# Half-size expert tiles spread among the full ones, and the weight splitting taken off GpSimd

## The diff under test

The 35 tiles from the fifth on come in turns of four full tiles and one half tile, where before the seven half tiles stood last. The routing table's columns are permuted to match. The tile loop is written out where a hardware loop held 24 steps. For these 35 tiles the weights are split by other engines: both roundings on ScalarE, both remainders on VectorE, none on GpSimd. ScalarE's list of a step now begins with the rounding of w2 of tile t+1, which waits for the down product of tile t-1 (it reads the buffer that is overwritten). VectorE's list has w1's remainder of tile t+2 behind the rows of tile t+2, and w2's remainder of tile t+1 after it.

```diff
@@ -67,12 +67,14 @@
     MAXT = NB * T // ET
     EARLY = 4
     NFU, NU = NF - EARLY, NT - EARLY
+    FULLS, TURN = 4, 5
     HB, LB = 2, 4
     CH = 128
     HALF, QV = C + C // 2, C + C // 2 + E // 2
     INFO = 8
     ROW = INFO + C + CL
     assert T == P and N == 512 and 2 * CL == P and NT > 2 * LB and EARLY == LB
+    assert NU == TURN * (E - 1) and NFU == FULLS * (E - 1)
     seen = N * (NG - 1)
     assert 2 * seen >= E * 3 * ET and seen >= (E - 1) * ET
 
@@ -312,7 +314,7 @@
             router_psum router_centred router_in std_ready prior_ready picked_ready base_ready tokens_ready place_psum gap_ready egap_ready slots_ready scattered
             counts_psum pad_tile_ready pads_ready pads_stored seen first_ready counted table_ready
             b1_in b1_psum b1_ready b1_stored
-            w_high w_low w2_split e_xT_psum x_high x_low e_up_psum e_hid e_hid_low e_down_psum
+            w_high w_low w2_high w2_split e_xT_psum x_high x_low e_up_psum e_hid e_hid_low e_down_psum
             e_picked e_y e_added
             d_wkv d_tok d_b d_c d_r d_qk d_v d_route d_init d_table d_exp d_pick d_w2
             p_a p_b p_c p_r p_qk p_count p_tok p_init""".split()
@@ -382,13 +384,7 @@
         def expert_steps(engine, step, first):
 
 
-            for j in range(first, LB):
-                step((j // LB, j % LB))
-            whole = (NF - 2) // LB
-            with engine.Fori(1, whole) as i:
-                for u in range(LB):
-                    step((i, u))
-            for j in range(whole * LB, NT + 1):
+            for j in range(first, NT + 1):
                 step((j // LB, j % LB))
 
         def shift(t, d):
@@ -418,6 +414,11 @@
         def at_least(t, n):
             return not isinstance(t[0], int) or number(t) >= n
 
+        def split_late(t):
+
+
+            return at_least(t, EARLY)
+
         def last_round(i):
             return isinstance(i, int) and i == NG + 2
 
@@ -431,8 +432,16 @@
 
             return 2 if at_least(t, 1) else 0
 
+        def is_short(j):
+
+
+            return j >= EARLY and (j - EARLY) % TURN >= FULLS
+
+        def shorts_before(j):
+            return max(j - EARLY, 0) // TURN
+
         def subtiles(t):
-            return ES if not isinstance(t[0], int) or number(t) < NF else ES // 2
+            return ES // 2 if is_short(number(t)) else ES
 
         def rows_of(t):
             return subtiles(t) * P
@@ -441,9 +450,16 @@
 
 
             j = number(t) + d + 1
-            if not isinstance(t[0], int):
-                return 16 * ES * j
-            return 16 * (ES * min(j, NF) + ES // 2 * max(j - NF, 0))
+            return 16 * (ES * j - ES // 2 * shorts_before(j))
+
+        def in_turn(ap):
+
+
+            slots = ap.rearrange("p (k r) -> p k r", r=TURN)
+            return slots[:, :, 0:FULLS], slots[:, :, FULLS]
+
+        def by_kind(ap):
+            return ap[:, 0:NFU].rearrange("p (k r) -> p k r", r=FULLS), ap[:, NFU:NU]
 
         def chunked(w, ap):
 
@@ -1270,6 +1286,12 @@
                 if at_least(t, HB):
                     act.wait_ge(S["e_up_psum"], FM * (number(t) - HB + 1))
                 nc.scalar.activation(w1_hi[b][:, :, :], w1_raw[b][:, :, :], ACT.Copy).then_inc(S["w_high"], 1)
+
+            def e_second_high(t):
+                b = t[1] % HB
+                act.wait_ge(e_w2[b], uses(t) * 16)
+                act.wait_ge(S["e_down_psum"], number(t) - HB + 1)
+                nc.scalar.activation(w2_hl[b][:, :, 0:C], w2_raw[b][:, :, :], ACT.Copy).then_inc(S["w2_high"], 1)
 
             def e_rows(t):
                 b = t[1] % HB
@@ -1409,6 +1431,8 @@
             e_rows(early(4))
 
             def e_step(t):
+                if shift(t, 1):
+                    e_second_high(shift(t, 1))
                 if shift(t, 2):
                     e_weights(shift(t, 2))
                 if shift(t, 1):
@@ -1542,7 +1566,7 @@
             rounds(pool, round_)
 
             def e_step(t):
-                if shift(t, 2):
+                if shift(t, 2) and not split_late(shift(t, 2)):
                     e_weights(shift(t, 2))
                 if shift(t, -1):
                     e_add(shift(t, -1))
@@ -1941,6 +1965,19 @@
                     dve.wait_ge(S["e_down_psum"], number(t) - HB + 1)
                 w2_chain.link(nc.vector.tensor_copy(w2_hl[b][:, :, 0:C], w2_raw[b][:, :, :]))
                 w2_chain.end()
+                nc.vector.tensor_tensor(w2_hl[b][:, :, C:2 * C], w2_raw[b][:, :, :], w2_hl[b][:, :, 0:C].bitcast(F32),
+                                        ALU.subtract).then_inc(S["w2_split"], 1)
+
+            def e_first_low(t):
+                b = t[1] % HB
+                dve.wait_ge(S["w_high"], splits(t))
+                dve.wait_ge(S["e_up_psum"], FM * (number(t) - HB + 1))
+                nc.vector.tensor_tensor(w1_lo[b][:, :, :], w1_raw[b][:, :, :], w1_hi[b][:, :, :].bitcast(F32),
+                                        ALU.subtract).then_inc(S["w_low"], 1)
+
+            def e_second_low(t):
+                b = t[1] % HB
+                dve.wait_ge(S["w2_high"], number(t) - EARLY + 1)
                 nc.vector.tensor_tensor(w2_hl[b][:, :, C:2 * C], w2_raw[b][:, :, :], w2_hl[b][:, :, 0:C].bitcast(F32),
                                         ALU.subtract).then_inc(S["w2_split"], 1)
 
@@ -2145,14 +2182,17 @@
             link(nc.vector.tensor_tensor(off_f[:, :], off_f[:, :], ok_f[:, :], ALU.mult))
             for n, tiles in ((0, 3.0), (1, 1.0)):
                 nc.vector.tensor_scalar(begun[:, n, :], exp_f[:, :], most[:, n:n + 1], tiles * ET, ALU.is_equal, ALU.mult)
-            nc.vector.tensor_scalar(expert_of[:, EARLY:NT], exp_f[:, :], float(E - 1), None, ALU.min)
+            for slots, kind in zip(in_turn(expert_of[:, EARLY:NT]), by_kind(exp_f)):
+                nc.vector.tensor_scalar(slots, kind, float(E - 1), None, ALU.min)
             link(nc.vector.scalar_tensor_tensor(off_f[:, :], exp_f[:, :], float(REGION), off_f[:, :],
                                                 ALU.mult, ALU.add))
             nc.vector.tensor_copy(tile_exp[:, EARLY:NT], expert_of[0:1, EARLY:NT])
             link(nc.vector.tensor_tensor(off_f[:, :], off_f[:, :], base_f[:, :], ALU.add))
             for n in range(2):
                 link(nc.vector.tensor_tensor(off_f[:, :], off_f[:, :], begun[:, n, :], ALU.add))
-            link(nc.vector.tensor_copy(tile_row[:, EARLY:NT], off_f[0:1, :]))
+            for slots, kind in zip(in_turn(tile_row[:, EARLY:NT]), by_kind(off_f[0:1, :])):
+                last = nc.vector.tensor_copy(slots, kind)
+            link(last)
             dve.sem_inc(S["table_ready"], 1)
             table.end()
             e_result(early(1))
@@ -2162,8 +2202,12 @@
                     e_low(shift(t, 1))
                 if shift(t, 2):
                     e_rows(shift(t, 2))
-                if shift(t, 1):
+                if shift(t, 2):
+                    e_first_low(shift(t, 2))
+                if shift(t, 1) and not split_late(shift(t, 1)):
                     e_weights(shift(t, 1))
+                if shift(t, 1) and split_late(shift(t, 1)):
+                    e_second_low(shift(t, 1))
                 if shift(t, 0):
                     if at_least(t, EARLY):
                         e_pick(t)
```

## The program it belongs to

```python
def _L1_ffn_ref(x, router_w, w1, b1, w2, b2):
    E, C, F, K = (8, 192, 768, 2)
    B, T, Cc = x.shape
    flat = x.reshape(-1, Cc)
    logits = flat @ router_w.T
    probs = jax.nn.softmax(logits.astype(jnp.float32), axis=-1)
    top_w, top_i = jax.lax.top_k(probs, K)
    top_w = (top_w / top_w.sum(-1, keepdims=True)).astype(x.dtype)
    out = jnp.zeros_like(flat)
    for e in range(E):
        w_e = jnp.sum(top_w * (top_i == e), axis=-1)[:, None]
        h = jax.nn.gelu(flat @ w1[e] + b1[e], approximate=False)
        out = out + w_e * (h @ w2[e] + b2[e])
    return out.reshape(B, T, Cc)
```

## Baseline

| what | value |
| --- | --- |
| median of three runs | 1707.38 us |
| profiled execution, its own time | 1710.83 us |
| its span in the profile | 1709.0 us |
| TensorE busy, matmuls | 1505.4 us (88%) |
| VectorE busy | 1387.8 us (81%) |
| ScalarE busy | 1170.3 us (68%) |
| GpSimd busy | 731.6 us (43%) |
| 1400 to 1500 us: TensorE, VectorE, ScalarE, GpSimd busy | 100.00, 97.08, 66.10, 73.51 us |
| 1600 to 1709 us: the same | 84.80, 92.06, 51.48, 74.30 us |

### One profiled run, no edit

One profiled execution on the slowest core, in us unless ns is written; L12 is line 12 of the kernel. 1 busy time (PEld: TensorE's weight loads), 2 busy tenths in 40 slices (PEclk: granted clock), 3 DMA queues, 4 the chain that ended last, 5 costly groups with the idle time before them and its releaser, 6 DMA issues. The chain is left out here.

```text
span 1709.0 us, 33178 instructions
## 1 busy us (share of the span) xinstructions
PE 1505.4 (88%) x10617; PEld 1215.3 (71%) x10617; DVE 1387.8 (81%) x2892; ACT 1170.3 (68%) x3256; POOL 731.6 (43%) x742
## 2 busy tenths in 40 slices
PE   4488998898898898898989898678999999999976
PEld 3366677676676676676667576557888999999976
DVE  5788688788788788788788764458899999998897
ACT  2357787887887886886887876675566666666643
POOL 1121132332332332431431331334677777777775
PEclk8799899999999999999999979769999999999988
DMA  4000011111011010110110100245766766677662
GB/s 125 28 29 29 10 54 38 36 53 37 35 53 37 35 53 28 44 53 28 44 53 10 45 27 10 74 153 167 181 169 165 171 163 168 164 169 169 151 153 62
DMA packets 116556, 139.70 MB, mean 82 GB/s; under 512 B 20881, under 2 KB 95362, under 8 KB 116482
## 3 DMA queue, kind: packets, MB, share of 16 engines
q1 hardware_dynamic: 87120, 107.30, 20.4%
q0 software_dynamic: 26592, 29.92, 9.2%
q10 hardware_dynamic: 2770, 1.56, 0.3%
HBM read 91.36 MB, written 42.44 MB: 78 GB/s over the span
## 5 line engine op out<-in xcount | busy, mean ns | idle before, releaser
L1520 POOL DMA_INDIRECT out<-ey,etoken x142 | 252.9, 1781 | 133.3 <-DMA out<-ey,etoken 67.1
L1246 ACT ACTIVATE probs<-ps,nmax 128x128 f32<-128x128 f32 x768 | 271.7, 407 | 21.6 <-DVE nmax L1804 21.4
L989 PE MATMUL ps<-w_hl,h_hi 128*128 128x384 f32 x852 | 250.1, 364 | 7.5 <-DVE ey L1990 7.0
L1292 ACT ACTIVATE h_full<-ps,eb 128x512 f32<-128x512 f32 (+1 forms) x234 | 158.2, 676 | 139.5 <-PE ps L974 139.3
L991 PE MATMUL ps<-w_hl,h_lo 128*128 128x192 f32 x852 | 214.3, 252 | 0.0
L1804 DVE TENSOR_REDUCE nmax<-ps 128x6 f32<-128x768 f32 x128 | 120.4, 951 | 94.9 <-PE ps L893 92.7
L1246 ACT ACTIVATION_READ_ACCUMULATOR probs<-ps,nmax 128x1 f32 x768 | 189.7, 247 | 0.0
L1951 DVE TENSOR_TENSOR h_lo<-h_full,h_hi 128x512 fp32r<-128x512 f32 (+1 forms) x234 | 162.0, 754 | 7.8 <-ACT h_hi L1293 7.6
L989 PEld LDWEIGHTS ps<-w_hl,h_hi 128*128 128x128 f32 x852 | 161.4, 189 | 8.4 <-issue 6.0
L1510 POOL TENSOR_TENSOR w_lo<-w_raw,w_hi 128x1536 fp32r<-128x1536 f32 x38 | 152.3, 4008 | 30.0 <-ACT w_hi L1272 30.0
L991 PEld LDWEIGHTS ps<-w_hl,h_lo 128*128 128x128 f32 x852 | 164.0, 193 | 0.0
(11 more groups left out here) (334 smaller groups left out, 3619.8 us busy)
## 6 DMA issues: line engine op xcount, KB each, us to landing
w_raw<-in_L_ffn_w SPq DMA_DIRECT2D x38, 576.0 KB, 4.8
ex<-expert_rows_in SPq DMA_DIRECT2D x32, 528.0 KB, 5.4
w_raw<-in_L_ffn_w SPq DMA_DIRECT2D x38, 384.0 KB
w_raw<-in_L_ffn_w SPq DMA_DIRECT2D x76, 192.0 KB
xt<-in_x SPq DMA_DIRECT2D x16, 768.0 KB, 4.5
hA_kept<-hA SPq DMA_DIRECT2D x16, 384.0 KB, 2.6
out<-resC SPq DMA_DIRECT2D x16, 384.0 KB, 2.6
expert_rows_in<-xt SPq DMA_DIRECT2D x9, 528.0 KB, 5.3
```

What stands on the lines that cost most here:

```text
L989: nc.tensor.matmul(ps[:, 4 + s, 0:2 * C], h_hi[b][:, m, q], w2_hl[b][:, m, :], start=(m == 0), stop=False)
L1246: last = nc.scalar.activation(probs[:, t % 2, HJ * c + j, :], ps[:, 4 + j, c * P:(c + 1) * P], ACT.Exp, bias=nmax[:, t, j, c:c + 1], accum ...
L1292: nc.scalar.activation(h_full[:, m, 0:n], ps[:, m % 4, 0:n], ACT.Gelu, bias=eb1[u][:, m:m + 1])
L1520: nc.gpsimd.indirect_dma_start(total, bass.IndirectOffsetOnAxis(ap=etoken[u][:, s:s + 1], axis=0), ey[b][:, s, :], None, bounds_check=NB * ...
```

## Forecast, written ahead of the run

TensorE was taken to bound the experts' stage; -33 + 13 + 25 + 5 = +10 us, shortened to +6 for overlap, gave 1713 us, range 1693 to 1727 us (slower 0.60).

## On the chip

The edit cost 2.2% of the run time.

The changed kernel took 1744.78 us (median of 4 runs, 1744.14 to 1754.04) where the kernel before took 1708.47 us (median of 4 here, 1707.10 to 1710.22). The ratio is 1.0216, 95% interval 1.019 to 1.0242: slower by 2.2%. The profiled execution after has a span of 1741.3 us.

The account below looks back on a forecast made before the run.

Parts of the forecast that it names:

- the balance of the half tiles: Half tiles spread among full ones: 33 us returned, against 25 us of stalls and perhaps 5 us at the end.
- 33 us returned by spreading them: Seven half tiles at 12.0 us each, needing about 7.3, could return 7 x 4.7 us among full tiles that TensorE covers.
- 25 us lost in stalls at them: At six half tiles, late GELUs and w1's remainder on VectorE cost two stalls of about 2 us each.
- 5 us at the end: At the kernel's end, a full tile's four scatters stand before the last half tile's two: perhaps 5 us lost.
- 4 us off for overlap: On the whole sum: stalls may overlap, so +10 us was shortened to +6.
- the 13 us for the full tiles: ScalarE's wait to round w2 delays the GELUs: about 0.6 us lost in most of 28 full tiles, 13 us.
- VectorE stays under TensorE's pace in full tiles: In full tiles VectorE gains w1's remainder, 1.8 us, loses w2's rounding, and still stays under TensorE's pace.

## Afterwards

### Why the prediction was right in direction and wrong in size

The forecast was slower, 1713 us with 1693 to 1727; the kernel took 1744.78 us. The main cause of the loss is the place of w2's rounding at the head of ScalarE's list, where it waits for a down product that ends late and holds up w1's rounding and the GELUs behind it. With only that instruction moved behind the GELUs and the rows, the kernel took 1704.55 us and its ratio to before went from 1.0216 to 0.9952.

The step that failed is the balance of the half tiles. The sum held 33 us returned by spreading them, 25 us lost in stalls at them, 5 us at the end and 4 us off for overlap, together a gain of 7. With the splitting moved and the half tiles left at the end, the kernel took 1726.54 us, 1.0089 of before; with them spread it is 1.0216. So spreading them cost about 22 us (0.0127 of 1708, give or take 7). A half tile took 9.73 us at the end and about 13.8 us in a turn of four full tiles and a half one (74.11 less three full tiles of 15.27, which wait for a GELU, and one of 14.52, which does not), where the forecast had 7.3 and two stalls of about 2. The direction was forecast by the 13 us for the full tiles alone; the spreading, which made the larger part of the loss, was forecast as a gain. Term by term:

- The wait at the head of ScalarE's list delays the GELUs, and TensorE loses about 0.6 us per full tile. Right, and close in size. The hole is 0.57 us; the whole full tile went from 14.52 to 15.27 us, and 22 of the 28 full tiles had the hole (all but the second one behind a half tile). 22 times 0.75 is 16.5 us, where 13 were put down.
- At a half tile there are two stalls of about 2 us each. Right as idle time: 1.00 and 0.69 us for GELUs, then 2.10 us for w1's remainder on VectorE. With w2's rounding moved to the end of its step, the first two shrank to one of 0.2 us and the third to about 1.5; with w1's remainder moved to the head of VectorE's step instead, the third was gone. But this term was sized too small: a half tile in a turn took 13.8 us, 6.5 more than 7.3, which is 39 us for six, where 25 were put down.
- What the size left out is first the clock: the stalls were counted as idle time only. Behind the 2.10 us hole the granted clock was 0.63 on average in a stretch of 4.6 us, with 1.00 before it, and the up product there took about 8.66 us. Behind the one hole of this kind that left the clock up, it took 7.10, so the slow clock cost 1.6 us. The low clock came behind five of the six such holes, 8 us that the sum did not hold. With the head of the list mended, the hole of 1.52 us left the clock at 1.00. The Trainium skill, TensorE: Matmul & The Clock Gate, Part 1, says that the gate lets through either half or all of the clock's pulses, and that activity is what lifts the throttle. The trace agrees: the hole ended at 1443.41 us, TensorE worked on without a pause, and the granted clock was 0.50 (1.2 GHz) from 1444.4 to 1445.4 us and 1.00 (2.4 GHz) from 1447.4 to 1448.4 us.
- The step from +10 us down to +6, as "stalls may overlap", failed too. They did not: a turn took 74.11 us, and 58.08 for four full tiles plus about 7.3 for half a tile's work leave 8.7 us. TensorE's waits of one turn (three of 0.57 at full tiles, then 1.00, 0.69 and 2.10) are 5.5 us of it and the slow clock 1.6. The rest lies in the work right behind the holes, as a hole of 0.57 us made a full tile 0.75 us longer; what it consists of is not shown.
- Spread among full tiles, the half tiles return 33 us, 4.7 us each. This was read too high, and its cause was missed. The forecast took 84.2 us for the seven half tiles at the end, 12.0 us each, less 7.3 for half a full tile's work. That stretch also held the down product of the last full tile, 6.89 us; from up product to up product a half tile took 11.4 us, so at most 29 us were there to return. And the half tiles were slow there largely because GpSimd's subtraction kept VectorE waiting: an addition of 128x2 numbers on VectorE took 4.58 us in that stretch of the kernel before, next to a GpSimd subtraction of 4.05 us. With the splitting moved and the half tiles left at the end they took 9.73 us each, although VectorE's own work had grown (1.76 us for w1's remainder in place of 0.76 for w2's rounding). With w2's rounding mended as well, the kernel took 0.9954 of the time before with the half tiles at the end and 0.9952 with them spread. So what was to be had at the half tiles came from the engines, and the turns returned nothing that these runs can tell.
- The Trainium skill, Perfetto Trace Analysis, Optimization Strategy, says that a kernel whose limiting engine changes over time may gain by interleaving the regimes. Here it gained nothing: with the splitting left as before, the turns alone took 1725.47 us, 1.0077 of before, since VectorE was busy 97 of 100 us and became the limit: from 1240 to 1700 us TensorE waited 17.0 us for VectorE's row remainders.
- A full tile's four scatters before the last half tile's two cost 5 us at the end. About right: from the last down product to the end of the span it was 12.6 us after (1728.7 to 1741.3) and 8.7 us before (1700.3 to 1709.0).
- VectorE stays under TensorE's pace in full tiles. Right: from 1400 to 1500 us VectorE's busy time went from 97.08 to 74.92 us. The kernel got slower all the same, since TensorE had set the pace there.

With the terms so corrected (16.5 for 13, 39 for 25, 29 for 33, nothing for overlap, 4 for 5), about 25 of the 32 us between forecast and result are accounted for; the rest is not.

### What to carry to other kernels

Each engine here works its list in order, so an instruction that waits for something late belongs behind the ones that another engine is about to need; ask of each new instruction not only what it costs but what stands behind its wait. Before mixing slow pieces into a fast stretch, ask why they are slow: if they meet another engine there, moving that engine's work may return the same where they stand. A stall of the matmul engine should be priced at its length plus what a lowered clock may take from the work behind it: 2.10 us of idle cost 1.6 us more here.

### What the runs showed of the hardware that was not expected

TensorE's clock fell behind short holes, and the length of a hole alone did not decide it. In the changed kernel it fell behind 2.10 us (a mean of 0.63 of full speed in the 4.6 us that followed), and of two holes of 2.04 us it fell behind one and not behind the other; with w2's rounding moved it stayed up behind 1.52 us. With the turns alone, the splitting as before, it fell once behind 1.68 us, where the up product took 8.7 us, and stayed up behind 2.08 and 2.69 us, where it took 7.1.

Operations of VectorE on two SBUF tiles stood still while a subtraction on GpSimd ran: three of 0.69 us took 6.22 us beside one of 4.09. The Trainium skill, SBUF — State Buffer, SBUF: two separate sides, calls the port pair of the two engines an exclusive lock and not a split of bandwidth. The trace agrees: 3 x 0.69 + 4.09 is 6.16 us.
